# A graph kernel whose ScalarE fetches one tile of each chunk of the second layer, row by row

### What is the reference?

```python
def _L1_gnn_ref(x, w_ij, edge_index, cutoff, Wq, Wk, Wv):
    q = (x @ Wq.T).reshape(n, N_HEADS, HEAD_DIM)      # 8 heads of 16
    k = (x @ Wk.T).reshape(n, N_HEADS, HEAD_DIM)
    v = (x @ Wv.T).reshape(n, N_HEADS, HEAD_DIM)
    src = edge_index[0]
    dst = edge_index[1]
    q_i = q[dst]
    k_j = k[src]
    v_j = v[src]
    w = w_ij.reshape(-1, N_HEADS, HEAD_DIM)
    alpha = jnp.sum(q_i * w * k_j, axis=-1) / jnp.sqrt(jnp.float32(HEAD_DIM))
    alpha = alpha * cutoff
    msgs = alpha[..., None] * v_j
    out = jax.ops.segment_sum(msgs, dst, num_segments=n)
    return out.reshape(n, HIDDEN)
...
x = _layernorm(x + _L1_gnn_ref(x, edge_attr_128, edge_index, edge_weight1, Wq, Wk, Wv), axis=-1)
```

### Which lines change?

In each of the 16 full chunks GpSimd leaves out the last tile, the 96th. ScalarE fetches it instead: it loads the 128 source indices into registers, 32 at a time, and issues one DMA of one row of 1 KB for each edge, into a side buffer that the second layer doesn't use otherwise (`ahead`). When all rows are there and the pair buffer is free (the third pair of the chunk has made its messages), ScalarE copies the tile (128x256, f32) to its place. VectorE waits for the other 15 tiles of the sixth pair and for the copy before L1607. ScalarE's fetch of the next chunk's tile stands behind `finish` of the chunk before.

```diff
@@ layer1
+    side = k["ahead"][:, 0:2 * FEAT]
+    SIDE_ROWS = P // SIDE_PARTS          (SIDE_PARTS = 4)
+    SIDE_BUF = (CHUNK_PAIRS - 1) % BUFS
@@ on_gpsimd
-                if tile >= TILES:
+                if tile >= TILES or (tile % CHUNK_TILES == SIDE_TILE and tile < SIDE_CHUNKS * CHUNK_TILES):
                     continue
@@ on_scalar
+        side_done = counter(act, "act_side1")
+        row_regs = [act.alloc_register(f"act_row1{u}") for u in range(SIDE_ROWS)]
+        act.dma_start(k["side_idx"], k["side_src"]).then_inc(side_idx_in, 16)
...
+        def fetch_side(c):
+            wait_here(act, side_copied, act.snap(side_done) + 1, act_gate)
+            for t in range(P):
+                if t % SIDE_ROWS == 0:
+                    act.reg_load(row_regs, k["side_idx"][0:1, bass.DynSlice(c * P + t, SIDE_ROWS)])
+                row = act.snap(row_regs[t % SIDE_ROWS], min_val=0, max_val=NODES - 1)
+                act.dma_start(side[t:t + 1, :], k["kv_table"][bass.DynSlice(row, 1), :]).then_inc(side_in[t // SIDE_ROWS], 16)
+
+        def copy_side(c):
+            wait_here(act, msg_made, act.snap(done) + (c * CHUNK_PAIRS + CHUNK_PAIRS), act_gate)
+            for i in range(SIDE_PARTS):
+                wait_here(act, side_in[i], act.snap(side_done) * (16 * SIDE_ROWS) + 16 * SIDE_ROWS, act_gate)
+            act.activation(kv[(CHUNK_PAIRS - 1) % BUFS][:, PAIR_TILES - 1, :], side, ACT.Copy).then_inc(side_copied, 1)
+            act.reg_add(side_done, side_done, 1)
+
+        act.sem_inc(side_copied, 1)
+        act.wait_ge(side_idx_in, 16)
         with act.Fori(0, passes) as r:
-            with act.Fori(0, CHUNKS - 1) as s:
+            fetch_side(0)
+            copy_side(0)
+            with act.Fori(0, CHUNKS - 2) as s:
                 finish(s, s * CHUNK_PAIRS + CHUNK_PAIRS)
+                fetch_side(s + 1)
+                copy_side(s + 1)
+            finish(CHUNKS - 2, (CHUNKS - 1) * CHUNK_PAIRS)
             finish(CHUNKS - 1, PAIRS, FIN_LAST)
@@ on_vector, chunk
-                dve.wait_ge(kv_in[buf], 16 * PAIR_TILES * ((long_uses if buf == 0 else short_uses) + i // BUFS + 1))
+                if buf == SIDE_BUF:
+                    by_side = i + 1 == CHUNK_PAIRS
+                    dve.wait_ge(kv_in[buf], side_rows + 16 * (PAIR_TILES * (i // BUFS + 1) - by_side))
+                    if by_side:
+                        wait_here(dve, side_copied, dve.snap(side_due) + 2, dve_gate)
+                else:
+                    dve.wait_ge(kv_in[buf], 16 * PAIR_TILES * ((long_uses if buf == 0 else short_uses) + i // BUFS + 1))
```

More of the change, by code:

```diff
@@ L55 @@
 RING_COLS = 2 * CHUNK_TILES * XROW
+SIDE_CHUNKS = CHUNKS - 1
+SIDE_TILE = CHUNK_TILES - 1
+SIDE_PARTS = 4
 RAW_TILES = 28
@@ L97, in wait_here, with program @@
     eng.sem_inc(gate, 1)
-def program(nc, xT, xpad, src_idx0, src_tile, dst_tile, dst_row, dst_runs, base_rep, last_rep, base_row,
+def program(nc, xT, xpad, src_idx0, src_tile, side_src, dst_tile, dst_row, dst_runs, base_rep, last_rep, base_row,
             ea_turned, ea, ew, w_linT, w_lin, att, w_edge, att_edge, wqkvT, rows, fin_row, ident, iota, node_of, own_tile, sel, sel_heads, fold,
@@ L131, in program @@
     idx1 = den_cols[:, 0:GROUPS1 * GROUP].bitcast(I32)
+    side_idx = den_cols[0:1, GROUPS1 * GROUP:GROUPS1 * GROUP + SIDE_CHUNKS * P].bitcast(I32)
     we_att = sb("we_att", [P, GROUP * HEADS0])
@@ L333, in program @@
         x_table=x_table, ai_table=ai_table, q_table=q_table, kv_table=kv_table, xpad=xpad,
-        ai_out=ai_out, src_idx0=src_idx0, src_tile=src_tile, dst_row=dst_row, dst_runs=dst_runs, ea_turned=ea_turned,
+        ai_out=ai_out, src_idx0=src_idx0, src_tile=src_tile, side_src=side_src, dst_row=dst_row, dst_runs=dst_runs, ea_turned=ea_turned,
         ea=ea, ew=ew, x1_table=x1_table, fin_sb=fin_sb, rows_sb=rows_sb, w_sb=w_sb, out=out, ident_sb=ident_sb, iota_sb=iota_sb,
@@ L338, in program @@
         rhs0=rhs0, raw_rows=raw_rows, raw_in=raw_in, prologue_over=prologue_over, ahead=ahead, back=back, score=score,
-        we_att=we_att, ring=ring, idx0=idx0, idx_all=idx_all, idx0_in=idx0_in, idx1=idx1, work=work, dst_all=dst_all, dst_pair=dst_pair, psum=psum, bank=bank, wide=wide)
+        we_att=we_att, ring=ring, idx0=idx0, idx_all=idx_all, idx0_in=idx0_in, idx1=idx1, side_idx=side_idx, work=work, dst_all=dst_all, dst_pair=dst_pair, psum=psum, bank=bank, wide=wide)
     first = layer0(nc, S, sb, shared)
@@ L1279, in layer1 @@
     by_group = lambda t: t.rearrange("p (u c) -> p u c", u=2)
+    side = k["ahead"][:, 0:2 * FEAT]
+    SIDE_ROWS = P // SIDE_PARTS
+    side_idx_in = S("side_idx_in")
+    side_in = [S(f"side_in{i}") for i in range(SIDE_PARTS)]
+    side_copied = S("side_copied")
     edge_w_in = S("edge_w_in")
@@ L1313, in layer1 @@
     MSG_CREDIT = BUFS
+    SIDE_BUF = (CHUNK_PAIRS - 1) % BUFS
+    assert SIDE_BUF == BUFS - 1 and SIDE_TILE == CHUNK_PAIRS * PAIR_TILES - 1 and TAIL_PAIRS < CHUNK_PAIRS
     def on_sync(sp):
@@ L1496, in on_vector @@
         kv_uses = [counter(dve, f"dve_kv_uses{what}") for what in ("_long", "_short")]
+        side_rows_due = counter(dve, "dve_side_rows1")
+        side_due = counter(dve, "dve_side1")
         w_uses = [counter(dve, f"dve_w_uses{e}") for e in range(2)]
@@ L1594, in chunk @@
             even_odd = [dve.snap(reg) for reg in w_uses]
+            side_rows = dve.snap(side_rows_due)
             for i in range(pairs):
@@ L1640, in chunk @@
                 dve.reg_mov(held[u], regs[2 * pairs - 2 + u])
+            dve.reg_add(side_rows_due, side_rows_due, 16 * (PAIR_TILES * ((pairs + BUFS - 1 - SIDE_BUF) // BUFS) - (not last_chunk)))
+            if not last_chunk:
+                dve.reg_add(side_due, side_due, 1)
             dve.reg_add(kv_uses[0], kv_uses[0], -(-pairs // BUFS))
@@ L1716 @@
         "src_tile": src_p[:slots1].reshape(GROUPS1 * GROUP, P).T,
+        "side_src": src_p.reshape(TILES0, P)[SIDE_TILE::CHUNK_TILES][:SIDE_CHUNKS].reshape(1, -1),
         "dst_tile": dst_p.reshape(TILES0, P).T,
```

### What did one profiled run look like?

One profiled execution on the slowest core, in us unless ns is written; L12 is line 12 of the kernel. 1 busy time (PEld: TensorE's weight loads), 2 busy tenths in 40 slices (PEclk: granted clock), 3 DMA queues, 4 the chain that ended last, 5 costly groups with the idle time before them and its releaser, 6 DMA issues.

```text
span 5010.1 us, 43409 instructions
## 1 busy us (share of the span) xinstructions
PE 2069.3 (41%) x10559; PEld 1716.4 (34%) x10559; DVE 2554.6 (51%) x4266; ACT 252.5 (5%) x644; POOL 3051.5 (61%) x3231
## 2 busy tenths in 40 slices
PE   2344443444454444454433334334333333333434
PEld 1233332323333333333323333333333333333333
DVE  1244444444444444444455555555556556555555
ACT  0000000000000000000010000000000000000000
POOL 6266666666666666666626666666666666666664
PEclk6566666666666666666665555555555555555555
DMA  5233443333344333434425555555555555555554
GB/s 135 75 102 104 115 114 100 105 103 103 103 115 116 104 99 99 110 98 116 116 87 189 182 185 186 186 181 183 188 179 188 189 178 189 189 175 187 190 177 133
DMA packets 359060, 710.61 MB, mean 142 GB/s; under 512 B 128675, under 2 KB 215972, under 8 KB 345828
## 3 DMA queue, kind: packets, MB, share of 16 engines
q0 software_dynamic: 128960, 323.63, 23.9%
q1 hardware_dynamic: 184200, 355.51, 21.1%
q10 hardware_dynamic: 45852, 30.97, 2.0%
HBM read 682.05 MB, written 27.79 MB: 142 GB/s over the span
## 4 chain that ended last, share of the span: by engine, by line
another core or an unknown queue 28%; issue 27%; POOL 22%; PE 7%; DVE 7%; DVEq 4%; ACT 2%; DMA 1%; SPq 1%; ACTq 1%; POOLq 0%
POOL ring L1369 22%; PE psum L710 3%; DVEq L1616 1%; DVE psum L1607 1%; DVE work L1521 1%; DVEq L1620 1%; ACT work L831 1%; PE psum L717 1%; ACT work L866 0%; PE psum L725 0%; PE psum L738 0%; SPq L554 0%; DMA ai_table<-ring 0%; PE psum L1404 0%
## 5 line engine op out<-in xcount | busy, mean ns | idle before, releaser
L595 POOL DMA_INDIRECT ring<-x_table,idx_all x1584 | 1498.3, 946 | 982.2 <-issue 452.1
L1369 POOL DMA_INDIRECT ring<-kv_table,den_cols x1516 | 1432.9, 945 | 796.0 <-issue 433.3
L1404 PE MATMUL psum<-work,ring 128*128 128x42 f32 x3200 | 706.3, 419 | 432.0 <-issue 407.0
L1404 PEld LDWEIGHTS psum<-work,ring 128*128 128x128 f32 x3200 | 690.9, 332 | 461.0 <-issue 434.3
L710 PE MATMUL psum<-work 128*42 128x132 f32 x3232 | 601.3, 362 | 83.5 <-issue 75.1
L1397 PE MATMUL psum<-ring,work 126*128 126x128 bf16 x1616 | 190.6, 312 | 1047.4 <-DVE ring L1613 1028.9
L710 PEld LDWEIGHTS psum<-work 128*42 128x42 f32 x3232 | 491.9, 160 | 159.8 <-issue 88.6
L1397 PEld LDWEIGHTS psum<-ring,work 126*128 126x128 bf16 x1616 | 164.0, 146 | 1062.8 <-DVE ring L1613 1044.1
L1531 DVE TENSOR_TENSOR sumT<-sumT,psum 128x42 f32 x202 | 39.0, 193 | 844.4 <-remote 841.1
L954 DVE TENSOR_TENSOR work<-dst_pair,psum 126x1024 bf16<-126x1024 int32 x204 | 249.1, 1221 | 214.7 <-issue 154.4
L1066 DVE TENSOR_TENSOR sumT<-sumT,psum 128x42 f32 x202 | 40.2, 199 | 479.5 <-PE psum L718 409.4
(11 more groups left out here) (214 smaller groups left out, 2021.2 us busy)
## 6 DMA issues: line engine op xcount, KB each, us to landing
dst_pair<-dst_row_dram SPq DMA_DIRECT2D x204, 512.0 KB
dst_pair<-dst_row_dram SPq DMA_DIRECT2D x101, 1024.0 KB
ring<-ea_dram SPq DMA_DIRECT2D x101, 1024.0 KB
ring<-x_table,idx_all POOLq DMA_INDIRECT x1584
ring<-kv_table,den_cols POOLq DMA_INDIRECT x1516
ea_pair<-ea_turned_dram SPq DMA_DIRECT2D x102, 128.0 KB
kv_table<-work ACTq DMA_DIRECT2D x16, 512.0 KB
ring<-q_table SPq DMA_DIRECT2D x202, 31.5 KB
```

The source lines that it names most:

```text
L595: pool.indirect_dma_start(x_rows[:, h * CHUNK_TILES + t, :], None, k["x_table"], bass.IndirectOffsetOnAxis(idx[h][:, t:t + 1], 0))\
L1369: pool.indirect_dma_start(kv[p % BUFS][:, t, :], None, k["kv_table"][0:NODES + WIN, :], bass.IndirectOffsetOnAxis(index[:, tile:tile + 1], ...
L1404: last = pe.matmul(sum_ps[u], message[e][:, u * GROUP + t, :], onehot[e][:, u * GROUP + t, :], start=t == 0, stop=t == GROUP - 1)
```

### What were the times without the change?

| what | before |
|---|---|
| time, median of 3 runs (lowest to highest) | 5017.28 us (5014.06 to 5018.69) |
| the profiled execution's own time | 5011.9 us |
| its span | 5010.1 us |
| GpSimd (POOL) busy | 3051.5 us, 61% |
| VectorE (DVE) busy | 2554.6 us, 51% |
| TensorE (PE) busy, matmul | 2069.3 us, 41% |
| ScalarE (ACT) busy | 252.5 us, 5% |
| L1369, POOL, gathers of keys and values with the second layer's indices | 1516 at 946 ns |
| L1404, PE, sums of messages, f32, a record for each half of a product | 3200 at 419 ns |
| store of finished rows by ScalarE (L1481), issue to landing | 2.2 us, median |
| granted TensorE clock in stretches of the second layer | 0.50 |
| mean busy share of the 16 DMA engines there | 0.55 to 0.58 |

### Did it help?

The edit cost 8.7% of the run time.

The changed kernel takes 5447.5 us, against 5014.8 us before in the same runs (8 each): a ratio of 1.087, 95% interval 1.085 to 1.088. That is 433 us more.

The account below looks back on a forecast made before the run. The prediction took a loop of VectorE and TensorE to bound the second layer: 0 us gained from 20 us fewer gathers, 0 us added by ScalarE's timely copy, so no measurable change, 5018 us, range 5008 to 5220 us.

Parts of the forecast that it names:

- 0.55 us for a row: ScalarE's fetch: two issues in a row are 0.55 us apart, so 128 rows take 70 us.
- the copied tile comes in time: Sixth pair of a chunk: ScalarE's copy causes no new wait of VectorE, so the sum is 0.
- a limit of 0.70 us a row: ScalarE's fetch: 90 us remain for 128 rows before VectorE's product with keys, 0.70 us each.
- The four loads of indices: ScalarE's fetch: with these loads the 128 rows' 70 us become perhaps 75 us.
- a row over 0.70 us: ScalarE's fetch, strongest way to the other side: 0.80 us a row gives 5216 us; slower by over 0.2%, chance 0.38.
- price of 205 us for each 0.1 us of a row: ScalarE's fetch over 16 chunks: each further 0.1 us a row beyond 0.80 us costs 205 us more.
- register work: ScalarE's fetch: work for a row's address, one possible reason for a row costing more than 0.70 us.
- a queue that is slow with small DMAs: ScalarE's fetch: a queue taking small DMAs slowly, the other possible reason for a row above 0.70 us.
- a loop of VectorE and TensorE: Second layer: the loop that closes runs through these two engines, and GpSimd doesn't bound it.
- 14.7 us for the sums: Second layer, each pair: VectorE can add TensorE's f32 sums only 14.7 us after TensorE begins them.
- GpSimd's 3.9 us of idle time in each pair: Second layer: about 4 us of slack, so the 20 us of gathers taken away only become longer idle time.
- the copy itself: ScalarE's copy of the fetched tile: an estimated 0.6 us.

### Why was the prediction wrong?

**The main cause of the 433 us.** VectorE waits for ScalarE's copy of the 96th tile, 45 us at a time (679 us in 15 waits), because fetching 128 rows one by one takes ScalarE 124.65 us. With 64 rows instead of 128 the kernel took 4976.2 us, where the kernel before took 4977.7 us on the same chip: the loss was gone. The rows are slow because of GpSimd's gathers: with the second layer's gathers left out (all but the last pair's), and loads and sums of the other engines kept, the 128 rows took 59.55 us.

**The step that failed: 0.55 us for a row.** The forecast said that the copied tile comes in time. It read the cost of a row from two DMA issues of ScalarE 0.55 us apart, made in the first layer at 2540 us, and set it against a limit of 0.70 us a row. The size of a single issue was no trap: undisturbed, a row takes 0.40 us, less than forecast. (The four loads of indices, put at about 5 us together, took 2.2 us each.) But in the changed kernel two speeds alternate while the gathers come and go, 0.40 us a row and about 2 us a row, and the mean is 0.97 us. The chunk's account closes: ScalarE was free at 3675.3 us. In the kernel before, VectorE's product with the keys of the sixth pair began 82.5 us after that point, and it could slip by 10.3 us without harm, which leads to 3768.1 us. The copy ended at 3804.3 us, 36.2 us late. The pair behind the wait then takes 16.1 us instead of 23.5 us, as GpSimd is silent in it, which gives 7.4 us back. 36.2 less 7.4 is 28.8 us, and the chunk grew by 28.9 us, from 141.4 to 170.3. The forecast had named a way to be wrong, a row over 0.70 us, and by its price of 205 us for each 0.1 us of a row 0.97 us would give about 550 us, before those 7.4 us a chunk. The reasons it gave for such a row weren't the ones: neither register work nor a queue that is slow with small DMAs is dear by itself, as a row with both takes 0.40 us; GpSimd's gathers make them so.

**The kernel before already showed the slow steps, off ScalarE.** The two DMA issues of SyncE for the query windows took 2.1 to 4.2 us with gathers running, where the kernel without gathers has them in 0.90 us. VectorE's short operations in finishing a chunk stood 1.4 us apart, with idle time put down to "issue"; without gathers they are 0.24 us apart. From the kernel before:

```profile
3506.03 3.57 SPq L1333 DMA_DIRECT2D ring<-q_table  x2
...
3511.09 0.16 DVE L1229 TENSOR_TENSOR ring<-ring 128x4 f32<-128x4 f32 x1 [1.25 <-issue]
...
3512.49 0.16 DVE L1231 SCALAR_TENSOR_TENSOR ring<-ring 128x4 f32<-128x4 f32 x1 [1.24 <-issue]
```

Idle time with that name, in even portions and on several engines at once, was the sign that an instruction doesn't cost there what it costs elsewhere; the price had to be taken from the stretch in which the new code would run.

**The bound was read wrongly too, which is worth about 28 us here.** The forecast took the second layer for a loop of VectorE and TensorE, with 14.7 us for the sums, and held GpSimd's 3.9 us of idle time in each pair for slack. Leaving out the 16 gathers alone, with nobody fetching the rows, gave 4950.0 us against 4977.7 us, 0.5% faster (interval 0.4 to 0.7%), and gathering 12 of 16 tiles of every pair gave 4419.6 us (one run). So the gathers set the pair. The sums themselves need 7.2 us to VectorE's addition when no gathers run. In the kernel before, TensorE's last sum ended at 3533.1 us by the profile, which models the ends of matmuls, about 7.6 us ahead of VectorE's addition at 3540.7. The addition came 3.2 us after the end of the latest gather, there and in most pairs. The first and the last of the 16 gathers between two such waits, in the kernel before:

```profile
3517.75 0.94 POOL L1369 DMA_INDIRECT ring<-kv_table,den_cols  x1 [4.05 <-remote]
...
3536.49 0.94 POOL L1369 DMA_INDIRECT ring<-kv_table,den_cols  x1 [0.30 <-issue]
```

GpSimd waits for these same sums before its 13th gather, so the loop is: 16 gathers, 19.7 us from the start of the first to the end of the last (3517.75 to 3537.43 us); 3.2 us until VectorE adds; 0.7 us until the next gather, 23.6 us in all. GpSimd's idle time was part of the path: an engine that is released by what its own work holds back has no slack, however long it waits. The Trainium skill, "Perfetto Trace Analysis", section "Per-instruction lifecycle: what the profiler-reported window actually captures", says that on every engine the wait for a semaphore and the propagation of its update fall outside the window that the profiler reports. That such time has no record of its own agrees with the 7.6 us without one here.

**What was right.** VectorE and TensorE got no more to do, and the copy itself was cheap (0.42 us, forecast 0.6). Neither helped.

**What stays open.** That the gathers cause both effects, the slow steps and the late sums, is shown by leaving them out; by which resource they do it is not. It isn't SyncE's traffic, work of the other engines or full DMA engines alone: in the changed kernel from 3614 to 3623 us SyncE had no load under way, TensorE and VectorE did nothing and the DMA engines were busy 0.36 of the time, and ScalarE's rows were slow; without gathers they were fast at a share of 0.89. Whether TensorE's sums end on time and their signal is late, or the sums themselves run slower under gathers, the trace can't say, as the ends of matmuls are modelled; their starts are equally spaced in both cases. The Trainium skill, "SBUF — State Buffer", in its part on the trap that VectorE blocks DMA, tells of the other direction: GpSimd can't write descriptors while VectorE holds the port pair that they share. Here the gathers kept their 1.25 us from one to the next beside VectorE's operations, so that case isn't this one.

### What carries over to other kernels?

Price a new instruction by rows of the stretch in which it will run, not by the same instruction elsewhere: the same row, with a DMA issue of 0.23 us in it, took 0.40 us or about 2 us, depending on what another engine was doing. Work moved from a busy engine to an idle one is worth its time only if the idle engine can deliver in time, so find the deadline in the trace and look for steps of that engine's sequencer near it. And before an engine's wait is called slack, ask whether the event that ends it depends on that engine's own work: leave a little of the work out and see whether the time moves.

### What did the runs show of the hardware that was not expected?

- While GpSimd's indirect gathers run back to back, most steps of ScalarE's sequencer take 0.70 us, register arithmetic included, instead of 0.03 to 0.23 us. In the stretches read, this begins 4 to 5 us after the gathers resume (3676.87 and 3682.3 us, 3700.82 and 3704.7 us) and ends about 3 us after the last one has ended (3621.65 and 3624.8 us). Full DMA engines alone don't bring it about: without gathers rows took 0.40 us at a share of 0.89.
- TensorE's sums reach VectorE 7.2 us after the first matmul without gathers, 8.7 us with 12 gathers a pair and 14.7 us with 16, with matmul starts spaced alike.
- Without gathers beside it, a DMA of one row of 1 KB is issued by ScalarE in 0.23 us, against 0.40 to 0.43 us for its DMAs over 128 partitions in the second layer; 128 rows, with loads of 32 registers at about 2.2 us each between them, take 59.55 us.
